# The order of products on TensorE in a decoder's first cross attention

### What does this kernel compute?

```
def _L0_xattn_ref(q, k, v, attention_mask, Wq, bq, Wk, bk, Wv, bv, Wo, bo, m_k, m_v):
    ...
    k_proj = k @ Wk.T + bk                     # k, v: the context, (16, 375, 256)
    v_proj = v @ Wv.T + bv
    kk = concatenate([k_proj, mk], axis=1)     # 64 memory keys behind them
    vv = concatenate([v_proj, mv], axis=1)
    scores = einsum('bhqd,bhkd->bhqk', qh, kh) / sqrt(dk)
    scores = where(pad_mask, -inf, scores)
    p_attn = softmax(scores, axis=-1)
    out = einsum('bhqk,bhkd->bhqd', p_attn, vh)
    return out.transpose(0, 2, 1, 3).reshape(B, Nq, D) @ Wo.T + bo
...
x = x + _L0_xattn_ref(_layernorm(x), ctx_1024, ctx_1024, ...)
```

### What does the change do?

It moves products among the slots of one step. Keys of the next batch are made in slots 3 and 7 (were 3 and 5), values in 11 and 15 (were 7 and 9), the output of two batches in 13 (was 11), queries in 5 (were 13), the norm's averages in 9 (were 14). So each chunk on TensorE is scores, mix, second product, one full-array product, and queries, averages and output come ahead of the second product. VectorE takes its half of the keys as soon as they are made and ScalarE after it, where it was the other way round. VectorE and ScalarE take what these products make in the same slots.

```diff
@@ TensorE
+            def wait_keys_read(pe, n, m):
+                pe.wait_ge(*k_read.after(At(n), m))
+                pe.wait_ge(*k_read_odd.after(At(n), m))
...
+                    if i == 5 and n % BATCHES_OF in (1, 2) and group + 1 < GROUPS:
+                        wait_keys_read(pe, n + 1, 0)
+                        queries(group + 1, n % BATCHES_OF - 1, 6)
+                    if i == 9 and beside.halves(n):
...
+                        beside.pe(pe, n, 6)
+                    if i == 13 and last and n % 2:
+                        pe.wait_ge(*v_read.after(At(min(n, NB - 1)), 0 if now else 1))
+                        output_of_two(n - 3)
                     if before and i % 4 == 2:
                         tiles(n - 1, i // 4)
-                    if i == 3 and before:
...
                     if i == 3 and n + 1 < NB:
+                        if before:
+                            pe.wait_ge(*v_read.after(At(n - 1), 1))
+                            pe.wait_ge(*added.after(At((n - 4) // 2)))
                         keys(n + 1, 0, 6)
-                    if i == 5 and n + 1 < NB:
...
-                    if i == 7 and now:
...
-                        values(n, 0)
-                    if i == 9 and now:
-                        pe.wait_ge(*v_read.after(At(n), 0))
-                        values(n, 1)
-                    if i == 11 and last and n % 2:
...
-                    if i == 13 and n % BATCHES_OF in (1, 2) and group + 1 < GROUPS:
...
-                    if i == 14 and beside.halves(n):
...
+                    if i == 7 and n + 1 < NB:
+                        wait_keys_read(pe, n + 1, 0)
                         if n % BATCHES_OF in (1, 2) and group + 1 < GROUPS:
                             pe.wait_ge(*q_read.after(At(group + 1), n % BATCHES_OF - 1))
-                        beside.pe(pe, n, 6)
+                        keys(n + 1, 1, 6)
+                    if i == 11 and now:
+                        wait_keys_read(pe, min(n + 1, NB - 1), 1)
+                        beside.wait_bank(pe, n)
+                        values(n, 0)
+                    if i == 15 and now:
+                        pe.wait_ge(*v_read.after(At(n), 0))
+                        pe.wait_ge(*added.after(At((n - 3) // 2)))
+                        values(n, 1)
@@ ScalarE
             def take_keys(n, m, bank):
-                act.wait_ge(*k_made.after(At(n), m))
+                act.wait_ge(*k_read_odd.after(At(n), m))
...
-                    if i in (3, 5) and n + 1 < NB:
-                        take_keys(n + 1, (i - 3) // 2, 6)
+                    if i in (3, 7) and n + 1 < NB:
+                        take_keys(n + 1, i // 4, 6)
                     if i == 7 and last:
                         invert(n - 2)
+                    if i == 9:
+                        beside.act_invert(act, n, 6)
                 beside.act_square(act, n)
-                beside.act_invert(act, n, 6)
@@ VectorE
             def take_odd_keys(n, m, bank):
-                dve.wait_ge(*k_read.after(At(n), m))
+                dve.wait_ge(*k_made.after(At(n), m))
...
+                    if i == 5 and n % BATCHES_OF in (1, 2) and group + 1 < GROUPS:
+                        take_queries(group + 1, n % BATCHES_OF - 1, 6)
+                    if i == 9:
+                        beside.dve_centre(dve, n, 6)
+                    if i in (3, 7) and n + 1 < NB:
+                        take_odd_keys(n + 1, i // 4, 6)
+                    if i == 11 and now:
+                        take_values(n, 0)
+                    if i == 13 and last and n % 2:
                         add_two(n - 3)
...
+                    if i == 15 and now:
+                        take_values(n, 1)
-                beside.dve_centre(dve, n, 6)
                 beside.dve_scale(dve, n)
```

More of the change, by code:

```diff
@@ L917, in _ @@
                         mix(n - 1, i // 4 - 1)
+                    if i == 5 and n % BATCHES_OF in (1, 2) and group + 1 < GROUPS:
[3 more added lines that the diff above has]
+                        wait_keys_read(pe, min(n + 1, NB - 1), 1)
+                        pe.wait_ge(*v_read.after(At(min(n, NB) - 1), 1))
+                        pe.wait_ge(*added.after(At((n - 4) // 2)))
+                        beside.pe(pe, n, 6)
@@ L926, in _ @@
                     if i == 3 and n + 1 < NB:
+                        if before:
+                            pe.wait_ge(*v_read.after(At(n - 1), 1))
+                            pe.wait_ge(*added.after(At((n - 4) // 2)))
                         keys(n + 1, 0, 6)
-                    if i == 5 and n + 1 < NB:
-                        pe.wait_ge(*k_read.after(At(n + 1), 0))
-                        pe.wait_ge(*k_read_odd.after(At(n + 1), 0))
-                        keys(n + 1, 1, 6)
-                    if i == 7 and now:
-                        pe.wait_ge(*k_read.after(At(min(n + 1, NB - 1)), 1))
-                        pe.wait_ge(*k_read_odd.after(At(min(n + 1, NB - 1)), 1))
-                        values(n, 0)
@@ L936, in _ @@
-                    if i == 9 and now:
-                        pe.wait_ge(*v_read.after(At(n), 0))
-                        values(n, 1)
-                    if i == 11 and last and n % 2:
-                        pe.wait_ge(*v_read.after(At(min(n, NB - 1)), 1))
-                        output_of_two(n - 3)
-                    if i == 13 and n % BATCHES_OF in (1, 2) and group + 1 < GROUPS:
-                        pe.wait_ge(*v_read.after(At(n), 1))
-                        pe.wait_ge(*added.after(At((n - 3) // 2)))
-                        queries(group + 1, n % BATCHES_OF - 1, 6)
@@ L1088, in _ @@
                         spread_denominators(n - 2)
[L1089 to L1093, removed]
+                    if i == 5 and n % BATCHES_OF in (1, 2) and group + 1 < GROUPS:
[7 more added lines that the diff above has]
+                    if i == 13 and last and n % 2:
                         add_two(n - 3)
-                    if i == 13 and n % BATCHES_OF in (1, 2) and group + 1 < GROUPS:
-                        take_queries(group + 1, n % BATCHES_OF - 1, 6)
-                beside.dve_centre(dve, n, 6)
+                    if i == 15 and now:
+                        take_values(n, 1)
                 beside.dve_scale(dve, n)
```

### What did one profiled run look like?

The page is one execution under the profiler, slowest core; times in us unless marked ns, Lnnn a source line. Parts: engine busy times, 40 slices in busy tenths (PEclk is TensorE's granted clock), DMA queues, the critical chain, the costliest instruction groups (busy, mean ns, idle before and its releaser), DMA issues. The chain is left out here.

```text
span 1692.2 us, 34537 instructions
## 1 busy us (share of the span) xinstructions
PE 1548.3 (91%) x13482; PEld 1009.8 (60%) x13482; DVE 910.8 (54%) x1888; ACT 807.4 (48%) x1583; POOL 462.2 (27%) x416
## 2 busy tenths in 40 slices
PE   8899999799999999999799999999788799899975
PEld 3345544445456666656565899999445566656652
DVE  4578787512555565555232211111175789677768
ACT  5365655433244544455432222222246688567776
POOL 0132433331000000000028400000640677556632
PEclk9999999899899999999789999999899899899988
DMA  7000000020100000000044599998258744100001
GB/s 262 1 1 1 2 1 1 20 63 1 59 20 12 19 20 20 20 11 2 8 142 156 194 329 325 333 325 288 86 155 209 167 96 97 23 13 13 2 1 44
DMA packets 147795, 149.89 MB, mean 89 GB/s; under 512 B 69890, under 2 KB 134850, under 8 KB 147634
## 3 DMA queue, kind: packets, MB, share of 16 engines
q1 hardware_dynamic: 144562, 140.34, 26.9%
q0 software_dynamic: 3072, 7.34, 1.4%
HBM read 120.14 MB, written 27.53 MB: 87 GB/s over the span
## 5 line engine op out<-in xcount | busy, mean ns | idle before, releaser
L2677 DVE TENSOR_TENSOR masked<-masked 128x512 f32<-128x512 f32 x70 | 49.7, 710 | 201.0 <-ACT masked L2579 201.0
L1033 DVE CUSTOM_DVE_ANT_0 fold_part<-psum,masked 112x439 f32<-112x439 f32 x256 | 141.9, 611 | 18.2 <-PE psum L853 17.4
L971 ACT ACTIVATE f_hidden<-psum,key_mask 125x448 f32<-125x448 f32 x192 | 105.9, 634 | 77.3 <-PE psum L873 77.3
L2520 PEld LDWEIGHTS psum<-mix_xb,mix_up 128*128 128x128 f32 x1120 | 130.6, 192 | 2.1 <-issue 0.4
L2520 PE MATMUL psum<-mix_xb,mix_up 128*128 128x128 f32 x1120 | 130.7, 275 | 0.0
L2530 PE MATMUL psum<-mix_down,masked 128*128 128x256 f32 x560 | 127.0, 380 | 0.1
L1584 PE MATMUL psum<-fold_full,hT 128*112 128x512 f32 x256 | 113.8, 597 | 3.0 <-DVE fold_part L2001 3.0
L2190 POOL TENSOR_TENSOR fold_part<-fold_part,a_rden 112x896 f32<-112x896 f32 x32 | 53.8, 1699 | 227.5 <-DVE a_rden L2049 227.5
L2530 PEld LDWEIGHTS psum<-mix_down,masked 128*128 128x128 f32 x560 | 103.5, 190 | 13.3 <-DVE masked L2677 0.4
L1114 POOL TENSOR_TENSOR x_mixT<-x_mixT,fold_part 128x448 f32<-128x448 f32 x16 | 15.7, 978 | 318.3 <-ACT fold_part L977 318.3
L2579 ACT ACTIVATE masked<-psum 128x512 f32<-128x512 f32 x70 | 41.8, 597 | 97.1 <-PE psum L2520 97.1
(11 more groups left out here) (356 smaller groups left out, 3301.6 us busy)
## 6 DMA issues: line engine op xcount, KB each, us to landing
mix_up<-in_moe_up SPq DMA_DIRECT2D x35, 1024.0 KB
mix_down<-in_moe_down SPq DMA_DIRECT2D x35, 1024.0 KB
offset_rows<-join_rows SPq DMA_DIRECT2D x16, 784.0 KB, 5.6
hrow<-offset_rows SPq DMA_DIRECT2D x16, 784.0 KB, 5.5
x_ctx<-in_ctxT SPq DMA_DIRECT2D x16, 375.0 KB, 3.1
slots_x<-masked SPq DMA_DIRECT2D x1, 4480.0 KB, 21.1
mix_rows<-slots_x SPq DMA_DIRECT2D x35, 128.0 KB, 2.7
slots_y<-mix_result SPq DMA_DIRECT2D x35, 128.0 KB, 2.9
```

What stands on the lines that cost most here:

```text
L971: nc.scalar.activation(probs[0:rows, 4 * (c % 2) + r], psum[0:rows, bank("tile", n, 4 * c + r), 0:G].rearrange("p (k t) -> p k t", k=4), A ...
L1033: nc.vector.tensor_tensor_reduce(unused[:, at], psum[0:T, at, 0:KEYS], masked[0:T, n * KEYS:(n + 1) * KEYS], -1.0, -3.0 * NEG, ALU.add, AL ...
L2520: mm = nc.tensor.matmul(psum[:, 2 * u + half, m * BLOCK:(m + 1) * BLOCK], e_up[:, w, c, (half * H4 + m) * P:(half * H4 + m + 1) * P], xb[: ...
L2677: nc.vector.tensor_tensor(e_hidden[:, u, half * H4:(half + 1) * H4], e_relu[:, half], e_relu[:, half], ALU.mult).then_inc(hidden_ready.sem, 1)
```

### What were the times without the change?

| | |
|---|---|
| device time, median of 3 | 1678.26 us (1674.23 to 1678.57) |
| span of the profiled execution | 1692.2 us, mean granted clock 0.957 |
| TensorE, busy share of the span | 91% |
| VectorE, ScalarE, GpSimd | 54%, 48%, 27% |
| 530 to 710 us: TensorE busy | 172.3 of 180 us, granted clock 1.00 |
| 710 to 770 us: TensorE busy | 57.4 of 60 us, granted clock 0.94 |

### What was expected?

The prediction took TensorE to bound the 16 batches of the first cross attention. Waits of 23 + 8 + 4 + about 4, some 39 us, less 11 us left, gave a gain of about 28 us: 1650 us, between 1636 and 1666.

### Did it help?

The kernel now needs 1.4% less time.

The changed kernel takes 1655.13 us (median of 4, 1652.95 to 1656.07) against 1678.14 us before (median of 4, 1674.23 to 1678.57): 23.0 us less, a ratio of 0.9855 with a 95% interval of 0.9826 to 0.9884. The prediction was 1650 us, between 1636 and 1666.

The account below looks back on a forecast made before the run.

Parts of the forecast that it names:

- The scores would lose about 23 us of waits and low clock: First cross attention: all 500 score products, busy 86.1 us, would take 63 us at 1.01 us for eight.
- The idle time ahead of values and keys, 12 us, would go: TensorE's idle 8.3 us ahead of value and 3.7 us ahead of key products, nearly all for VectorE's half of the keys.
- The waits for the added maxima, about 4 us, would go: Tile products waiting for added maxima, once 1.33 us where a late norm product holds VectorE; about 4 us to win.
- Low clock: TensorE in the first cross attention: counted with the score products' waits, together some 23 us.
- VectorE takes its keys first, while ScalarE still does exponentials: In the 16 batches: VectorE no longer waits 2.58 us for ScalarE's half of the keys; no separate gain given.
- Leave 11 us for the start and for new short waits: 11 us of the pool not won: empty pipeline at the start, and new waits, as VectorE takes 1.39 us for queries.
- the 39 us of waits: Pool of TensorE's waiting in the first cross attention: 23 + 8 + 4 + about 4 us.
- The way to the other side, VectorE late at its keys: VectorE holds back ScalarE, about 0.7 us in each of 16 batches; 1689 us with nothing won; slower has chance 0.06.

### Why was the prediction right, and what it mis-sized?

The main cause: in the kernel before, TensorE's scores waited in six rotating banks for ScalarE's exponentials of the second product; the change puts a full-array product behind nearly every second product, and the scores' busy time fell from 87.6 to 67.2 us. The kernel took 1655.13 us instead of 1678.14. With the full-array product ahead of the second product instead, and the keys read in the changed order, the scores took 120.5 us and the kernel 1696.32 us, 41 us more than the changed one.

**The scores would lose about 23 us of waits and low clock.** Right: 20.4 us, of which 1.8 us were low clock (three groups of 1.43 to 1.82 us in the stretches of half clock).

**The idle time ahead of values and keys, 12 us, would go.** Right in kind, a third in size: 7.7 us are left. The waits for the keys are nearly gone (1.3 us), but TensorE now waits 3.1 us for VectorE's queries and 3.0 us for the centring in the norm. Behind both, only one group of second products lies before the bank's next user. 1.85 us of the centring and the 1.3 us for the keys fall at the start, where the pipeline is still empty.

**The waits for the added maxima, about 4 us, would go.** Right only in part: no idle time of TensorE is put down to VectorE's addition any more, where it had been 3.8 us, but some of the wait has moved into the second products. The norm's scaling was what held VectorE, and its averages are now made five slots earlier. Still, three times VectorE does 1.08 us of scaling (from 629.87 us, for one) ahead of the maxima, and the second product then takes 2.08 us, 0.56 more than the usual 1.52; with VectorE's maxima shortened it took 1.55 us there. Of the 3.08 us of one second product, which the prediction put to such a wait, 0.9 us were the clock, at a grant of 0.50: behind an equal wait and at 1.00 it took 2.19 us (650.63 us). The new place of the averages was not run by itself.

**Low clock.** The prediction counted it among the scores' waits. Two of the kernel before's stretches of half clock follow such waits for the maxima (746 to 752 us, and most of 490 to 494 us). The longest, at the start of the stage (0.83 in the mean from 440 to 470 us), does not, and it is not tied to the order of products: there the grant was 1.00 with the old order and VectorE's keys first, though the time was the same (1678.16 us), and 0.94 with the new order and ScalarE's keys first. In these stretches three groups of key products took 2.67 to 2.87 us instead of 1.53 and one of values 3.57 instead of 1.96, together 5.3 us more than in the changed kernel.

**VectorE takes its keys first, while ScalarE still does exponentials.** Right as a condition, and more than the prediction made of it: with ScalarE first again, the changed kernel takes 1671.25 us, 16 us of the 23 given back. The two engines read the same bank one after the other: the second starts 0.04 us after the first has ended (504.64 + 0.67 to 505.35). The Trainium skill, page "PSUM — Partial Sum Buffer", section "PSUM bank collisions raise a hardware error", says that ScalarE and VectorE must not access the same partitions of one bank at the same time, reads included. The kernel's waits keep the two apart, as the 0.04 us show; no run here tried them together. With ScalarE first, VectorE waits for ScalarE's turn at the bank (2.38 us idle in the chunk shown by the trace), and the next row maxima begin 1.39 us behind their scores instead of 1.03 us. VectorE first in the kernel before, without the new order, took 1678.16 us against 1678.49, no difference. So neither part has the gain alone: the order of products alone is worth about 7 us (1671.25 against 1678.49), the order of readers nothing, both together 23.

**Leave 11 us for the start and for new short waits.** This is the term that was mis-sized: of the 39 us of waits that the prediction meant to win 23 came, so 16 stayed. It looked for losses at the start and at the queries, and each has 3.1 us. It missed the other half of the ring of banks: the second product takes the banks that the scores have left, after VectorE has read the maxima. Before, mostly either a full-array product lay between scores and second product, or the scores were so drawn out by their own wait that VectorE had the first two maxima in time. Where neither held, the kernel before had the same wait: at 722.26 us, behind scores of 1.03 us and a mix, its second product took 1.73 us. Now the mix alone, 0.97 us, lies between in most chunks, and the second product then stands 0.38 us (1.52 against 1.14). Second products went from 81.5 to 90.4 us busy. With VectorE's maxima shortened from 612 to 383 ns they fell to 74.3 us and the kernel to 1637.69 us, 17.4 us below the changed one.

**The way to the other side, VectorE late at its keys,** did not come: in the chunk looked at it starts on them 0.11 us after the scores behind them have started (504.64 against 504.53), having been idle for 1.02 us. From 430 to 800 us it stands 38.0 us in 29 waits for the key products, so it is there before them.

What the waits show adds up to 19.6 us (20.4 + 4.3 + 3.8 - 8.9). With the 5.3 us of half clock in keys and values it is 24.9 us, against 25.2 us by which the stage is shorter in the two traces; between the times it is 23.0 us. What the clock is worth in other executions was not measured.

### What carries over to other kernels?

Where two products take turns in a ring of banks, each waits for the other's reader, so a filler product moved from one gap to the other moves a wait too: look for both readers, and price both gaps by the time from the product's start to its reader's end. A wait inside a group of merged matmuls has no idle time in the profile; it shows as the same group at 1.01 and at 2.39 us. So a wait whose bracket is gone may only have moved inside a group. A change of order may need a second change, in who reads first, to be worth anything: try the parts alone before crediting one.

### What was not expected of the hardware?

TensorE's granted clock fell from 1.00 to 0.50, that is from 2.4 to 1.2 GHz, soon after short idle times. Before 745.15 us the kernel before had run scores and mixes at 1.00, then stood 1.33 us; the grant was 0.96 from 744 to 746 us and 0.50 from 746 to 752. The idle time alone does not decide: an equal one ahead of 650.63 us cost no clock (1.00 from 650 to 710 us), while one of 0.77 us ahead of 487.55 us was followed by 0.59 from 490 to 494. In the changed kernel the longest idle time between 470 and 760 us is 0.51 us, and the grant was 1.00 throughout. But it was 1.00 from 440 to 470 us as well, where TensorE stood 1.27, 1.85 and 1.24 us within some 12 us (ahead of 444.71, 450.57 and 455.77 us). So these runs show that the clock can fall behind idle times of 0.77 and 1.33 us, and not what decides it.
